# Mix's weights transposed on the host, scaled per input row and split to fp16 state by state in the first sequence

**Trace summary.** The page is one execution under the profiler, slowest core; times in us unless marked ns, Lnnn a source line. Parts: engine busy times, 40 slices in busy tenths (PEclk is TensorE's granted clock), DMA queues, the critical chain, the costliest instruction groups (busy, mean ns, idle before and its releaser), DMA issues. The chain is left out here.

```text
span 1616.8 us, 15193 instructions
## 1 busy us (share of the span) xinstructions
PE 1256.5 (78%) x4344; PEld 599.3 (37%) x4371; DVE 1314.8 (81%) x1440; ACT 966.9 (60%) x1589; POOL 1210.8 (75%) x704
## 2 busy tenths in 40 slices
PE   4776877878778776877646569998998989899464
PEld 2333323333233332423225434344444534444333
DVE  2888888988888988889968538888788788888567
ACT  5775666756656576565614566675675567556174
POOL 5879697887978879799938338698679669888141
PEclk9899899998999989899986669998999999899777
DMA  5220110211102011020033100000000000000001
GB/s 103 77 79 27 53 53 0 79 46 53 53 8 79 27 61 45 0 79 27 0 123 134 39 1 1 1 0 1 1 1 1 1 1 1 1 1 1 9 1 39
DMA packets 16269, 52.65 MB, mean 33 GB/s; under 512 B 3960, under 2 KB 10240, under 8 KB 11328
## 3 DMA queue, kind: packets, MB, share of 16 engines
q1 hardware_dynamic: 15424, 50.18, 8.6%
q0 software_dynamic: 768, 1.57, 0.8%
HBM read 49.91 MB, written 1.84 MB: 32 GB/s over the span
## 5 line engine op out<-in xcount | busy, mean ns | idle before, releaser
L656 ACT ACTIVATE ps<-delta,tok_par 128x512 f32<-128x512 f32 x384 | 257.3, 685 | 131.7 <-DVE decay L1099 87.6
L482 POOL TENSOR_TENSOR dbu<-xdt,decay 128x512 f32<-128x512 f32 x192 | 243.2, 1279 | 91.4 <-ACT decay L899 87.6
L427 POOL TENSOR_TENSOR dbu<-xdt,arena 128x1536 f32<-128x1536 f32 x85 | 301.6, 3548 | 0.2 <-issue 0.2
L1567 PE MATMUL ps<-arena,ident 128*128 128x512 f32 x512 | 268.2, 650 | 10.0 <-DVE arena L1104 10.0
L1319 DVE TENSOR_TENSOR_SCAN hs<-ps,dbu 128x512 f32<-128x512 f32 x192 | 228.4, 1210 | 12.2 <-ACT ps L891 9.4
L899 ACT ACTIVATE decay<-ps,rmax 128x512 f32<-128x512 f32 x192 | 131.1, 683 | 116.8 <-PE ps L1714 110.5
L891 ACT ACTIVATE ps<-delta,mix_par 128x512 f32<-128x512 f32 x192 | 131.7, 686 | 54.8 <-DVE hs L1319 53.9
L1099 DVE TENSOR_TENSOR_SCAN hs<-ps,dbu 128x512 f32<-128x512 f32 x129 | 148.8, 1204 | 12.7 <-ACT ps L656 12.5
L1099 DVE TENSOR_TENSOR_SCAN decay<-ps,dbu 128x512 f32<-128x512 f32 x129 | 148.7, 1203 | 11.9 <-ACT ps L656 10.3
L1567 PEld LDWEIGHTS ps<-arena,ident 128*128 128x128 f32 x512 | 104.1, 207 | 122.8 <-issue 113.5
L427 POOL TENSOR_TENSOR decay<-xdt,arena 128x1536 f32<-128x1536 f32 x42 | 147.6, 3514 | 0.0
(11 more groups left out here) (282 smaller groups left out, 2935.3 us busy)
## 6 DMA issues: line engine op xcount, KB each, us to landing
arena<-b_scratch SPq DMA_DIRECT2D x32, 1024.0 KB, 4.7
xdt<-in_L_attn_W_in SPq DMA_DIRECT2D x3, 1536.0 KB, 6.6
decay<-in_L_attn_W_in SPq DMA_DIRECT2D x3, 1536.0 KB, 6.7
out<-h SPq DMA_DIRECT2D x4, 384.0 KB, 2.6
arena<-in_L_tok_in_proj_w SPq DMA_DIRECT2D x2, 576.0 KB, 5.6
zs<-in_L_ffn_w_in SPq DMA_DIRECT2D x1, 768.0 KB, 9.4
arena<-in_L_tok_out_proj_w SPq DMA_DIRECT2D x2, 288.0 KB, 3.6
decay<-in_L_attn_W_in SPq DMA_DIRECT2D x1, 576.0 KB, 4.1
```

Of the source, the lines that this page charges most:

```text
L427: g.tensor_tensor(dbu_slot(i), xdt_t, row.to_broadcast([P, NC, T]), ALU.mult).then_inc(s("dbu_done"), 1)
L482: g.tensor_tensor(dbu[:, u % 2, c, :], xdt_m[:, c, :], b_m[:, c, :], ALU.mult).then_inc(s("m_dbu_done"), 1)
L656: A(bank(decay_bank(n, c)), delta2[:, it % 2, c, :], ACT.Exp, scale=A_tok[:, it // SEQS, c, n:n + 1]).then_inc(s("decay_ready"), 1)
L1567: last = mm(bank(c), ident[:, :], prod[:, n % 2, c, :], start=False, stop=n == NS - 1)
```

**Starting point.**

- median time of 3 runs: 1618.97 us (1617.27 to 1620.0)
- the profiled execution's own time / its span: 1618.6 us / 1616.8 us
- PE busy: 1256.5 us, 78%
- DVE busy: 1314.8 us, 81%
- ACT busy: 966.9 us, 60%
- POOL busy: 1210.8 us, 75%
- chain that ended last: PE 17%, issue 11%, POOL 9%, DVE 6%, ACT 4%
- DMA: 52.65 MB, mean 33 GB/s

**Reference program.**

```python
# Mix, per sequence of 512 tokens
p = einsum('bld,od->blo', xn, W_in)         # W_in: 13104 x 192
z, u, dth = p[..., :D], p[..., D:2*D], p[..., 2*D:2*D+R]     # D = 384, R = 48
Bpar, Cpar = the other 2 * 384 * 16 columns, as (l, 384, 16) each
dt = clip(softplus(dth @ W_dt.T + dt_bias)); dA = exp(dt * A); dBu = dt * u * Bpar
h = dA * h + dBu ; y = sum_n(Cpar * h)      # a scan over the 512 tokens
res = xn0 @ W_res.T ; out = (norm(y * silu(z)) + res) @ W_out.T
# FFN
w_q = clip(round(w / mean(|w|)), -1, 1) * mean(|w|)   # for w_in and w_out
```

**Modification.** The host now hands over Mix's input projection transposed, as 35 units: unit 0 is the 48 rows of dt (padded), 1 is u, 2 is z, then B and C of each state in turn. A unit is 128 x 2 x 384 floats: input rows 0 to 127, and rows 128 to 191 twice. The scale is one per input row, shared by all outputs: the row's sum of absolute values, taken by ACT in passes 0 to 6 of the tower, five units a pass, from a staging buffer of two slots. In the last pass DVE forms the inverses and one common factor, and units 0 to 2 are split to fp16 (ACT the high parts, DVE the low ones). Units 3 to 6 are split by DVE alone between the tower and Mix, units 7 to 34 (two a unit of Mix) in the first sequence of Mix, high parts on ACT, low parts on DVE. The row scale goes into `lnp`, the scale of Mix's normalised input. The stage of its own is gone: no row maxima, no POOL scaling, no PE transposes, no PSUM. W_out, W_dt, W_res and FFN's weights come transposed; FFN's are summed and rounded in the last sequence of Mix and copied to bf16 after it. Layer norm's statistics are taken first for sequence 0, later for the rest. Layer 1's tower weights are loaded one pass earlier.

```diff
+            def units_for_sums(it):                       # SyncE
+                for k in range(5 * it, 5 * it + 5):
+                    if k >= 2:
+                        sp.wait_ge(s("w_summed"), k - 1)
+                    stage_unit(k)
...
+            for k in range(N_UNITS):
+                if k < 2:
+                    sp.wait_ge(s("w_summed"), N_UNITS - 1 + k)
+                else:
+                    sp.wait_ge(s("w_low"), k - 1)
+                stage_unit(N_UNITS + k)
...
-            def scale_group(q, odd):                      # GpSimd
...
-                    g.tensor_tensor(scaled_a[:, put, :], stages[odd][:, rows, 0:P], inv.to_broadcast([P, 4, P]), ALU.mult)
...
+            def sum_unit(k):                              # ScalarE
+                name, count = staged(k)
+                act.wait_ge(s(name), count)
+                A(wstage[:, k % 2, 0, :], wstage[:, k % 2, 0, :], ACT.Abs, accum_out=wsum[:, 0, k:k + 1])
+                A(wstage[:, k % 2, 1, :], wstage[:, k % 2, 1, :], ACT.Abs, accum_out=wsum[:, 1, k:k + 1]).then_inc(s("w_summed"), 1)
+
+            def high_parts(k):
+                name, count = staged(N_UNITS + k)
+                act.wait_ge(s(name), count)
+                cols, slot = unit_cols(k), (N_UNITS + k) % 2
+                A(unit_part(k, 0), wstage[:, slot, 0, 0:cols], ACT.Copy, scale=winv[:, 0:1])
+                A(unit_part(k, 2), wstage[:, slot, 1, 0:cols], ACT.Copy, scale=winv[:, 1:2]).then_inc(s("w_high"), 1)
+
+            def weights_between(it, n):
+                if it < ITS - 1 and n in (0, 1, 5, 12, 13):
+                    sum_unit(5 * it + (0, 1, 5, 12, 13).index(n))
...
+                    high_parts(n - 8)
...
-                        A(W[:, w_tiles(q, k), :].rearrange("p a o -> p (a o)"), bank(2 * k + i), ACT.Copy).then_inc(s("w_high"), 1)
...
+                if b == 0 and n + 2 < NS:
+                    for k in (7 + 2 * n, 8 + 2 * n):
+                        high_parts(k)
...
+            inverse_deviations(1, others)
             normal_tokens(0)
+            inverse_again(1, others)
...
+            def scales(n):                                # VectorE
+                if n == 5:
...
+                    v.tensor_reduce(ws[:, :], wsum[:, :, :], AX.X, ALU.add)
...
+                    v.reciprocal(winv[:, :], ws[:, :])
...
+            def remainders(k):
+                cols, slot = unit_cols(k), (N_UNITS + k) % 2
+                v.scalar_tensor_tensor(unit_part(k, 1), wstage[:, slot, 0, 0:cols], winv[:, 0:1], unit_part(k, 0), ALU.mult, ALU.subtract)
+                low = unit_part(k, 2, 64)
+                v.scalar_tensor_tensor(low, wstage[64:P, slot, 1, 0:cols], winv[64:P, 1:2], low, ALU.mult, ALU.subtract).then_inc(s("w_low"), 1)
...
-            def row_maxima(q, odd):
...
-            def low_parts(q):
...
+            deviations(0, range(TT))
+            mean_squares(0, first)
+            shifts(0, first)
+            both_parts(3)
+            both_parts(4)
+            deviations(1, range(TT, SEQS * TT))
...
+                if b == 0 and n + 2 < NS:                 # VectorE, behind the products of unit n
+                    for k in (7 + 2 * n, 8 + 2 * n):
+                        low_parts(k)
...
             clip_delta(0)
+            mean_squares(1, others)
+            both_parts(6)
+            shifts(1, others)
...
-            def turn(q, odd):                             # TensorE
...
             def b_rows(u, c):
...
+                if u < NS and c == 0:
+                    pe.wait_ge(s("w_low"), 3 + 2 * u + 1)
...
             def c_rows(u, c):
+                if u < NS and c == 0:
+                    pe.wait_ge(s("w_low"), 4 + 2 * u + 1)
```

More of the change, by code:

```diff
@@ L96, in build_program @@
         dt_w = part([R, DI])
+        xnT = part([HK, 2, T])
+        sp_l = part([P, NC, T])
+        u1 = part([P, NC, T])
         out_w = part([P, NC, DM])
@@ L108, in build_program, with unit_cols, unit_part, tile_part @@
         assert tok_end <= ARENA, tok_end
[L111 to L117, removed]
+        N_UNITS = 3 + 2 * NS
+        UNIT_WORDS = 3 * NC * P // 2
+        def unit_cols(k):
+            return P if k == 0 else NC * P
+        def unit_part(k, i, p0=0):
+            words = unit_cols(k) // 2
+            first = i * words + (3 * P // 2 + (k - 1) * UNIT_WORDS if k else 0)
+            return arena[p0:P, first:first + words].bitcast(f16)
+        def tile_part(tile, i, m):
+            if tile == 2 * NC:
+                k, j = 0, 0
+            elif tile < 2 * NC:
+                k, j = (2, tile) if tile < NC else (1, tile - NC)
+            else:
+                j, n = divmod(tile - MIX_TILES, NS)
+                k, j = (3 + 2 * n, j) if j < NC else (4 + 2 * n, j - NC)
+            return unit_part(k, i)[:, j * P:j * P + m]
+        SMALL_WORDS = 3 * P // 2 + 2 * UNIT_WORDS
+        assert SMALL_WORDS + 2 * NS * UNIT_WORDS <= ARENA
+        at[0] = SMALL_WORDS
+        f_w1T = part([HK, 2, 2 * HID], bf16)
+        f_w2T = part([P, HID // P, DM], bf16)
+        f_first = at[0]
+        f_w1 = part([HK, 2, 2 * HID])
+        f_w2 = part([P, HID // P, DM])
+        F_STATES = 4
+        assert at[0] <= SMALL_WORDS + 2 * F_STATES * UNIT_WORDS
+        at[0] = f_first
         f_x = part([P, SEQS * TT, DM])
         end = at[0]
-        at[0] = 0
+        at[0] = f_first
         f_yg = part([P, SEQS * TT, HID])
@@ L252, in decay_bank, with staged, highs_of @@
             return DECAY_BANK[(n + c) % 2]
[L254 to L274, removed]
+        def staged(load_index):
+            return "w_loaded%d" % (load_index % 2), 16 * (load_index // 2 + 1)
+        def highs_of(k):
+            return k + 1 if k < 3 else k - 3
         assert used[0] <= 208 * 1024 - 1024, used[0]
@@ L306, in projections, with stage_unit @@
                 load(dt_w[:, :], t["L0_tok_dt_proj_w"][lay], "x_w_loaded")
+            def stage_unit(load_index):
+                load(wstage[:, load_index % 2, :, :].rearrange("p i o -> p (i o)"), t["mix_units"][load_index % N_UNITS], "w_loaded%d" % (load_index % 2))
+            def units_for_sums(it):
[3 more added lines that the diff above has]
+                    stage_unit(k)
             def input_weights(lay):
@@ L332, in _ @@
                 load(lnr[:, k, :], t[name].rearrange("(o k) -> o k", o=1).to_broadcast([P, DM]), "mix_par_loaded")
+            units_for_sums(0)
             for it in range(1, ITS):
-                if it == SEQS:
-                    sp.wait_ge(s("dtp_done"), NC * it)
+                spread_b_rows(it)
+                if it == SEQS - 1:
+                    sp.wait_ge(s("dtp_done"), NC * SEQS)
                     projections(1)
-                    sp.wait_ge(s("z_done"), NC * it)
+                    sp.wait_ge(s("z_done"), NC * SEQS)
                     input_weights(1)
-                spread_b_rows(it)
+                if it + 1 < ITS:
+                    units_for_sums(it)
                 if it == SEQS:
@@ L355, in _ @@
[L355 to L364, removed]
@@ L365, in _ @@
-            load(stages[1][0:HK, NC:NC + 4, :].rearrange("p a k -> p (a k)").rearrange("p (a n) -> p a n", a=2),
-                 t["L0_attn_W_out"].rearrange("(a p) n -> p a n", p=HK), "small_staged")
-            load(stages[1][:, NC + 4, 0:NC * RM].rearrange("p (c r) -> p c r", c=NC), t["L0_attn_W_dt"].rearrange("(c p) r -> p c r", p=P), "small_staged")
+            sp.wait_ge(s("skip_done"), ITS)
+            sp.wait_ge(s("delta_ready"), ITS)
+            load(woutT[:, :, :], t["mix_out"], "small_loaded")
@@ new lines, in _ @@
+            load(wdtT[:, :], t["mix_dt"], "small_loaded")
+            load(wres, t["mix_res"], "small_loaded")
+            for k in range(N_UNITS):
+                if k < 2:
+                    sp.wait_ge(s("w_summed"), N_UNITS - 1 + k)
+                else:
+                    sp.wait_ge(s("w_low"), k - 1)
+                stage_unit(N_UNITS + k)
+            sp.wait_ge(s("m_c_done"), NC * ((SEQS - 1) * NS + F_STATES))
+            sp.wait_ge(s("m_b_done"), NC * ((SEQS - 1) * NS + F_STATES))
@@ L370, in _ @@
+            load(f_w1, t["ffn_in"], "f_w_loaded")
+            load(f_w2, t["ffn_out"], "f_w_loaded")
             sp.wait_ge(s("m_out_done"), 2 * SEQS)
@@ L666, in exp_and_ln @@
                 nc.scalar.preload_act_table_set("natural_log_exp_and_others")
+            def sum_unit(k):
[12 more added lines that the diff above has]
+                    sum_unit(5 * it + (0, 1, 5, 12, 13).index(n))
+                if it == ITS - 1 and n == 6:
+                    act.wait_ge(s("A_mix_clamped"), 1)
+                    A(A_mix, A_mix, ACT.Exp).then_inc(s("A_mix_exp"), 1)
+                if it == ITS - 1 and n in (8, 9, 10):
+                    if n == 8:
+                        act.wait_ge(s("w_inverses"), 1)
+                    high_parts(n - 8)
             def prepare(nx, n):
@@ L767, in _ @@
[L767 to L784, removed]
```

(249 more changed lines are left out.)

96 lines of the change are left out of this document (18 added, 78 removed).

**Effect.** The edit cost 1.7% of the run time.

The changed kernel takes 1647.35 us (1647.12 to 1647.95, 4 runs) against 1619.49 us (1617.27 to 1620.56, 4 runs): ratio 1.0174, 95% interval 1.0157 to 1.0192. It is slower by 28 us. The profiled execution's span went from 1616.8 to 1645.9 us.

What follows compares the result with a forecast made beforehand. The prediction took the weight-preparation stage between tower and Mix, where nothing else runs, to be on the path: 93 us removed less 46 us coming back, about 47 us faster, 1572 us, range 1545 to 1600.

Steps and rivals of the forecast that it cites:

- The stage that leaves the path: Between the tower's last add and Mix's first token spread: 97.5 us of weight preparation shrink to about 4, so 93 us leave.
- Mix's start: Start of Mix: loses 4 us, since ACT's second set of roots waits for DVE behind the clipped delta.
- The sums in the tower: Tower: ACT's 35 sums total 42 us, mostly fitting its idle time; 8 us counted as delay to decays.
- The last pass: Tower's last pass: DVE is full, so small scale operations and three low parts add their own length, about 10 us.
- The first sequence: Mix's first sequence: 14 units get extra ACT copies and DVE subtractions, PE waits for low parts; 1.5 us each, 21 us.
- The rival named in the prediction: First sequence in lockstep (56 us), sums holding up decays in full (30), last pass 15: 1627 us; chance of slower 0.05.
- FFN's weights: Mix's last sequence: preparing FFN's weights there adds 3 us.

**Why the prediction was wrong.**

The forecast was 1572 us; the kernel took 1647.35 us. The main cause is where the split stands in the order of the engines in Mix's first sequence. That sequence grew by 91.1 us, from 132.1 to 223.2, and with the same operations and waits moved to an earlier place on ACT and DVE it took 163.6 us and the kernel 1591.8 us, 27 us faster than before the change. So 59.6 of the 91.1 us are order (56 us when the time is taken from the token spread on, since the earlier place also shifts the sequence's first product). The other 31.5 us remain at the earlier place, and there DVE is full (159.6 of 163.6 us busy). The earlier place was run once; its gain of 55.6 us over the changed kernel is far beyond the 7 us by which 13 runs of the kernel before differ.

- **The stage that leaves the path: right.** Forecast 93 us between the tower's last add and Mix's first token spread, measured 93.9.
- **Mix's start: right.** Forecast 4 us lost, since ACT's second set of roots waits for DVE; measured 5.3, and ACT waits 9.1 us there for DVE's statistics, the named place.
- **The sums in the tower: smaller.** Forecast 8 us for ACT's sums of the weight rows, measured 1.8 in seven passes, no more than runs of one kernel differ. The two sums of a unit take 0.51 us each and their accumulator reads 0.19, 1.4 us together; ACT's busy share rose from 64 to 69 of 100 us and DVE's stayed at 89, so they fit into ACT's idle time.
- **The last pass: mis-sized.** Forecast 10 us for DVE's small operations and three low parts at their own length, measured 17.3. The three low parts took 11.0 us: two of their second subtractions (64 x 384) took 3.69 us each instead of some 0.55, beside a POOL product of 3.75 us. The rest is the small operations, of which one on 128 x 2 elements took 2.54 us, beside a POOL product too.
- **The first sequence: the step that failed.** "I take 1.5 us a unit, 21 us" counted the split as throughput: four subtractions on DVE against its idle time, plus a wait for a low part. It named PE's wait for the low part but not what that part waits for. ACT's high part stands at the end of ACT's unit, behind the copy of the B tile that PE makes in that unit; DVE's low part behind the products with C tiles of that unit; PE's next B tile behind the low part. With the split only two states ahead this closes a ring of 14.6 us. Opening one side is not enough: with the split three states ahead the sequence took 195.3 us (PE now waits 32.5 us for a DVE add that stands behind the low parts, and ACT and DVE still alternate), with ACT's high parts alone moved to the earlier place 202.3 us, with DVE's low parts alone moved 221.3 us. Taking ACT out by giving its high parts to DVE gave 230.5 us. Only both places together opened the ring. The work term by itself was also low: 31.5 us remained beside the 21 forecast. The subtractions averaged 0.84 and 0.90 us in the changed kernel and 0.94 and 0.99 us at the earlier place, not 0.55, so the earlier place did not win by shorter operations.
- **The rival named in the prediction was the right one, at a chance of 0.05.** It was lockstep of load, ACT, DVE and PE, 56 us at 4 us for each of the 14 units that split, with 30 us for the sums and 15 for the last pass: 1627 us. (Put in for the forecast's own 21, 8 and 10 us, these terms make 1634 us, not 1627.) The sequence's 91.1 us are 6.5 us for each of the 14 units, and the 59.6 us that went with the order are 4.3. The load took no part: ACT's high parts never waited for it, and the transfers landed in 3.1 us (median). The sums cost 1.8 us, not 30. Part of the ring's size is the TensorE clock: PE, which stops once in each of these units, was granted 0.82 of full speed in the sequence, 0.97 before and 0.93 with the split at its earlier place; what the clock alone costs was not measured.
- **FFN's weights: smaller term, under-sized.** Forecast 3 us, measured 8.5 in the fourth sequence and 1.5 behind it. DVE's four operations that scale and round these weights took 8.5 us there (3.21, 3.14, 1.62 and 0.54), as much as the stretch grew; no run moves them.

**What to carry to other kernels.**

When work is moved from a stage of its own into a running pipeline, busy shares say only whether it could fit. Write down, for each engine, what stands ahead of the new instruction in program order and what stands behind it, and follow that around: if the new piece waits for this unit's product and the next unit waits for the piece, the engines take turns whatever their load. The place then matters more than the amount (here 56 to 60 us against 32), and it must be right on every engine of the ring.

**What the runs showed of the hardware.**

The same subtraction on DVE (L1197) had very different lengths, by what POOL was doing. The last line is from Mix's first sequence, the others from the last pass of the tower, all of the changed kernel:

```profile
775.07 3.42 POOL L443 TENSOR_TENSOR dbu<-xdt,arena 128x1536 f32<-128x1536 f32 x1
...
775.97 2.54 DVE L1163 TENSOR_SCALAR ws<-ws 128x2 f32<-128x2 f32 x1
...
806.31 3.75 POOL L443 TENSOR_TENSOR decay<-xdt,arena 128x1536 f32<-128x1536 f32 x1
806.78 3.69 DVE L1197 SCALAR_TENSOR_TENSOR arena<-wstage,winv,arena 64x384 f16<-64x384 f32 x1
...
962.76 0.62 DVE L1197 SCALAR_TENSOR_TENSOR arena<-wstage,winv,arena 64x384 f16<-64x384 f32 x1
```

At 962.76 POOL was idle, and 0.62 us is the operation alone; at 806.78 it ended 0.4 us behind the POOL product that had begun ahead of it. The Trainium skill, "SBUF — State Buffer", section "Who interferes with whom", says that a DVE instruction with two inputs in SBUF contends with a GpSimd instruction that reads SBUF. The trace agrees: this subtraction reads two SBUF operands, and it took 3.69 us beside the product against 0.62 us alone. The operation on 128 x 2 elements at 775.97 reads a single tensor and ended 0.02 us behind the POOL product beside it, so in this one instance a short operation with one tensor input, too, lasted as long as the product.
